# Paged attention with a page merge: key pages stored ahead of value pages, and eight tiles of Q rotated late in place of four

## What was changed

The key chunks of the merge are stored first, in the order of the thirds, and the value chunks behind them; GpSimd issues the gather of the first group's new keys before it waits for a value store. Two chunks of Q (6 and 7) are only summed ahead of the loop and their eight tiles are rotated one in each of eight written-out attention tiles, where before it was one chunk in four tiles. One chunk is rotated ahead of the merge no more: chunks 4 and 5 are rotated behind it. The counts of unused products become 5, 2, 1 and 2, 2, 1, 1 (from 6, 3, 1 and 3, 3, 1, 1).

```diff
-        Q_ORDER = (0, 1, 2, 3, 4, 7, 5, 6)
-        Q_LATE = (7,)
+        Q_ORDER = (0, 1, 2, 3, 6, 7, 4, 5)
+        Q_LATE = (6, 7)
...
             gather_cache(0, *keys[:3])
-            pool.wait_ge(upd_v_stored[ORDER[0]], 16)
-            gather_cache(0, *values[:3])
 
             for j in range(WR):
                 pool.wait_ge(upd_k_stored[j], 16)
             gather_new(0, KG, k_in, upd[0])
+            pool.wait_ge(upd_v_stored[ORDER[0]], 16)
+            gather_cache(0, *values[:3])
...
             rotate_q(3)
-            rotate_q(4)
+            only_sum_q(6)
             only_sum_q(7)
             for i in range(2 * WR):
                 lay_back(i)
+            rotate_q(4)
             rotate_q(5)
-            rotate_q(6)
...
-            for n in range(4):
-                stage(n, n, 0)
+            for n in range(8):
+                stage(n, n % 4, n // 4)
                 rotate_late(n)
-            with dve.Fori(1, NT // 4 - 1) as i:
+            with dve.Fori(2, NT // 4 - 1) as i:
...
-                for i, (kv, j) in enumerate(LAYS):
-                    act.wait_ge(laid, i + 1)
+                for kv, j in ((kv, j) for kv in range(2) for j in ORDER):
+                    act.wait_ge(laid, LAYS.index((kv, j)) + 1)
...
             pe.wait_ge(q_rstd, QC - 1)
-            stay_busy(6, 7)
+            stay_busy(5, 7)
             pe.wait_ge(k_in[0], 32)
-            stay_busy(3, 7)
+            stay_busy(2, 7)
             pe.wait_ge(kt_set, 1)
             stay_busy(1, 7)
...
-                    stay_busy((3, 3, 1, 1)[j], 7)
+                    stay_busy((2, 2, 1, 1)[j], 7)
```

## What the kernel has to compute

```python
x = x + einsum('bct,bcd->bdt', x, L0_weights[cond])
q, k, v = x @ Wq.T, x @ Wk.T, x @ Wv.T            # split into heads
q, k = rope(rms(q, q_scale), pos), rope(rms(k, k_scale), pos)   # pos = kv_lens + 0..31
k_blocks = k_blocks.at[blk, :, off, :].set(k)     # new tokens into the pages of the table
v_blocks = v_blocks.at[blk, :, off, :].set(v)
k_all, v_all = k_blocks[table], v_blocks[table]   # every sequence's pages
scores = where(in_window, einsum('bghtd,bgsd->bghts', q, k_all) * SCALE, -inf)
o = einsum('bghts,bgsd->bghtd', softmax(scores), v_all)
x = x + o @ Wo.T
```

## Where the time went without the edit

| | |
|---|---|
| time, median of 3 runs | 401.62 us (400.43 to 402.1) |
| profiled execution | 402.2 us, span 400.4 us |
| busy in the span | TensorE 347.8, VectorE 344.7, ScalarE 271.2, GpSimd 216.2 us |
| 182 to 206 us of the span | TensorE busy 23.82 of 24.00 us, VectorE 23.53 |
| TensorE, one tile in that stretch (chain of waits) | 187.84 to 195.33 us = 7.49 us |
| granted TensorE clock, share of full speed | 0.75 from 142.1 to 149 us, 1.00 from 149 to 160 us |
| rotation of one Q chunk, VectorE | 105.46 to 110.78 us |
| merge, VectorE | 112.60 to 127.35 us, 0.68 us idle in it |
| gather of new pages, median time to landing between 100 and 155 us | 5.3 us (keys) |

### Profiler output for the unedited kernel

How to read it: one execution, slowest core, us unless ns; L and a number is a source line. 1 busy time by engine, 2 the same in 40 slices (tenths; PEclk the granted TensorE clock), 3 DMA queues, 4 the chain that set the end, 5 groups by cost and what they waited for, 6 DMA issues and landing times.

```text
span 400.4 us, 13122 instructions
## 1 busy us (share of the span) xinstructions
PE 347.8 (87%) x5068; PEld 261.1 (65%) x5068; DVE 344.7 (86%) x650; ACT 271.2 (68%) x870; POOL 216.2 (54%) x238
## 2 busy tenths in 40 slices
PE   0459998999630789999999999999999999999995
PEld 0248787787420235777777777777777777777774
DVE  5994987889999759999998998998999999999832
ACT  1257767664412105987888888888888888888781
POOL 5000587878902136775765775775775775674200
PEclk9999999999965689999999999999999999999999
DMA  5999974472799743234334334343334333332001
GB/s 186 218 412 314 299 242 150 164 255 87 273 381 421 278 143 119 79 93 144 98 112 145 97 101 133 105 121 121 95 103 137 103 111 123 106 117 88 15 28 41
DMA packets 28040, 63.63 MB, mean 159 GB/s; under 512 B 12876, under 2 KB 21996, under 8 KB 23185
## 3 DMA queue, kind: packets, MB, share of 16 engines
q0 software_dynamic: 11760, 33.16, 26.1%
q1 hardware_dynamic: 13280, 23.62, 17.5%
q10 hardware_dynamic: 2976, 6.55, 4.5%
HBM read 93.08 MB, written 21.50 MB: 286 GB/s over the span
## 4 chain that ended last, share of the span: by engine, by line
PE 53%; DMA 19%; issue 9%; POOL 8%; DVE 8%; SPq 1%; ACT 1%; POOLq 0%; DVEq 0%
PE bank L1137 15%; PE bank L1103 11%; PE bank L1147 8%; PE bank L1115 7%; PE bank L1124 7%; POOL new_rows L391 7%; DMA new_rows<-in_k_blocks 7%; DMA arena<-new_rows 5%; PE bank L1095 4%; DMA updated_k<-arena 3%; DVE arena L764 3%; DVE arena L756 2%; PE bank L1076 2%; DMA q_rows<-in_l_w,ints 2%; DMA arena<-updated_k,ints 1%
## 5 line engine op out<-in xcount | busy, mean ns | idle before, releaser
L756 DVE STREAM_TRANSPOSE arena<-arena 128x1024 f32<-128x1024 f32 x64 | 121.3, 1897 | 4.2 <-DMA arena<-updated_k,ints 4.2
L940 ACT ACTIVATE arena<-bank,arena 128x176 f32<-128x176 f32 x256 | 100.0, 407 | 18.3 <-DVE arena L764 17.9
L764 DVE TENSOR_REDUCE arena<-bank 128x2 f32<-128x352 f32 x128 | 59.9, 508 | 21.4 <-PE bank L1103 21.4
L1137 PEld LDWEIGHTS bank<-arena 88*64 88x64 f32 x2048 | 64.9, 138 | 14.6 <-issue 10.6
L1137 PE MATMUL bank<-arena 88*64 88x32 f32 x2048 | 72.0, 224 | 1.2 <-issue 0.2
L947 ACT ACTIVATE arena<-bank 88x512 f32<-88x512 f32 x128 | 69.0, 589 | 1.0 <-PE bank L1115 1.0
L436 POOL TENSOR_SCALAR arena<-consts,small 128x176 f32<-128x176 f32 x32 | 30.1, 941 | 59.7 <-PE bank L1103 59.6
L953 ACT ACTIVATE arena<-bank 88x512 f32<-88x512 f32 x64 | 38.1, 595 | 33.8 <-PE bank L1124 33.7
L391 POOL DMA_INDIRECT new_rows<-arena,ints x32 | 37.2, 1164 | 42.8 <-DMA new_rows<-in_k_blocks 33.3
L940 ACT ACTIVATION_READ_ACCUMULATOR arena<-bank,arena 128x1 f32 x256 | 53.0, 207 | 0.0
L1103 PE MATMUL bank<-arena 32*64 32x176 f32 x1024 | 52.8, 320 | 0.0
(11 more groups left out here) (147 smaller groups left out, 536.0 us busy)
## 6 DMA issues: line engine op xcount, KB each, us to landing
arena<-new_rows SPq DMA_DIRECT2D x3, 2048.0 KB, 12.3
x_res<-in_x SPq DMA_DIRECT2D x4, 1024.0 KB, 8.2
out<-arena SPq DMA_DIRECT2D x32, 128.0 KB, 1.7
updated_k<-arena ACTq DMA_DIRECT2D x3, 1024.0 KB, 9.3
updated_v<-arena ACTq DMA_DIRECT2D x3, 1024.0 KB, 9.5
consts<-in_consts SPq DMA_DIRECT2D x1, 885.5 KB, 5.3
l_rows<-q_rows SPq DMA_DIRECT2D x1, 512.0 KB, 3.1
new_rows<-arena,ints POOLq DMA_INDIRECT x32
```

The source lines that it names most:

```text
L756: dve.transpose(turned[p][:, cols].rearrange("p (g k o) -> p g o k", g=G // 2, o=BLOCK), buf[p][:, cols].rearrange("p (g o d) -> p g o d", ...
L764: ins = dve.tensor_reduce(NMAX[m][:, 2 * r:2 * r + 2], S_PS[2 * c_ + r][:, 0:2 * KEYS].rearrange("p (y k) -> p y k", k=KEYS), AX.X, ALU.min)
L940: ins = act.activation(PR[c_][:, u, :], S_PS[2 * c_ + r][:, KEYS * y:KEYS * (y + 1)], ACT.Exp, bias=NMAX[m][:, u:u + 1], scale=-1.0, accum ...
L1137: ins = pe.matmul(O_PS[c_][64 * x:64 * (x + 1), 64 * y + HD * r:64 * y + HD * (r + 1)], PT[m % 4][0:CH, at_:at_ + 64], VR[n2][0:CH, from_: ...
```

## Forecast, written ahead of the run

The prediction took the hand-over from page merge to attention loop as the bound: second key group 4.4 us earlier, less 2.1 us for added rotations, gives 2.3 us gained and 399.4 us, range 396.8 to 402.2.

## On the chip

Run time went up by 2.1%.

The changed kernel took 415.44 us in the median of 6 runs (408.18 to 435.98), the kernel before 401.28 us (400.43 to 402.1): slower, ratio 1.0209 with a 95% interval of 1.0156 to 1.0262, which is 8.4 us of 401.28. The profiled execution took 411.19 us, span 409.4.

The account below looks back on a forecast made before the run.

Parts of the forecast that it names:

- the path to the first keys: Hand-over from page merge to attention loop: last key store lands near 129 us, not 135.4; first keys turned near 137, not 142.1.
- the bound on the second key group: Gather of its new pages, issued at 147.92 us: about 1 us earlier gains about 4.4 us; unmoved, the gain is 3.1.
- The products: Ahead of the first scores on TensorE: one unused product less takes about 1.35 us off the path.
- The late rotations: One added rotation in each of tiles 4 to 7: VectorE tile of 8.02 us against TensorE's 7.49, costing 2.1 us.
- The rival: Value stores hold up key and second-group gathers: 1.5 us gained, late rotations cost 4.8, about 404.9 us; slower given 0.10.

## Afterwards

### Why the prediction was wrong

It forecast 399.4 us: a start of the second key group that comes 4.4 us earlier, less 2.1 us for the added rotations. (By its own rows the start would come 4.2 us earlier, at 152.2 us, which changes nothing here.) The main cause of the slower result is the new order of page stores and gathers: made alone it took the kernel before from 401.36 to 405.17 us (ratio 1.0091, 1.0069 to 1.0113), and putting it back in the changed kernel halved the loss, from a ratio of 1.0209 to 1.0106. The four added rotations alone gave 403.65 us (1.0054), the fewer products alone 401.5 us (1.0007). Their losses sum to 1.0152, and the rest comes when the parts meet: the new order with the fewer products, without the added rotations, gave 1.0222, where the two alone sum to 1.0098.

- **The step that failed: the path to the first keys.** The prediction took the store of the last key chunk to land at 129 us instead of 135.4, and concluded that the first keys are turned at 137 instead of 142.1. The store did land early, at 129.9 us: issued at 126.0, it took 3.9 us instead of 10.4. The keys were turned at 143.05 us all the same. The gather of new keys also waits for the gather of the same group's old keys, and the prediction left that out. In the kernel before the old keys had landed at 134.2 us, only 1.2 us ahead of the store, so by these rows an earlier store by itself had 1.2 us to give and not 5. In the changed kernel they landed at 136.78 us, since their gather took 11.88 us instead of 9.3, and the new keys were asked for at 137.66 us instead of 136.22. With the order of the stores changed alone that gather took 11.0 us, with the order of the gathers changed alone 9.6; with both orders put back in the changed kernel it took 10.7, so the order of the stores is part of it and not all.
  The time gained ahead of the merge was lost in it: VectorE began it 1.6 us earlier (111.03 us for 112.60) and then waited 2.84 us for the last new rows to be read back.
  The Trainium skill, in the page "DMA: Bandwidth & Descriptors", section "Queues, rings and completion order", says that each DMA engine takes turns between the queues that have work for it. The trace fits this: the gather of old keys, asked for at 124.90 us, landed 6.9 us behind a store of another queue that was issued at 126.0 us, and the next gather of old keys, at 146.10 us with the stores done, took 6.01 us.
- **The step that failed with it: the bound on the second key group.** The prediction said that its gather of new pages comes 1 us earlier, or at worst stays at 147.92 us. It came at 152.88. GpSimd issues its gathers in the program's order, and each new-page gather waits for the old pages to land. Putting the first group's old value pages behind its new keys moved their gather from 127.27 to 139.16 us, and those behind it by about 5 us. The gather order alone gave a ratio of 1.0082, the store order alone 1.0062: either delays this chain. VectorE then waited 1.91 us for the second key group and turned it at 157.73 us instead of 156.41.
- **Left out: TensorE's clock.** The prediction priced the tiles at TensorE's full-clock pace of 7.49 us. In the profile of the changed kernel TensorE stood idle for 2.23 us at 160 us and then, from about 165 us, ran at the lower of its two levels until 178.9 us (32 products in 1.92 us instead of 1.13), which took 5.4 us from it.
  The Trainium skill, in "TensorE: Matmul & The Clock Gate", section "HAM oscillation — how this bites in real kernels", tells of waits for DMA between bursts of products that let the clock fall again. The trace of the changed kernel agrees: the idle time stands behind a gather that landed late. But with the order of before put back in the changed kernel the clock fell too, behind 0.49 us of idle time that no late gather caused.
  The kernel before with only the order of the gathers changed shows a fall with all unused products in place, 1.27 us idle and then a clock of 0.58 from 160 to 170 us, so the cut of the products is not needed for one.
- **The products: mis-sized, and worth nothing.** The prediction gave 1.35 us for one product less ahead of the first scores. From the arrival of the keys to the first scores it took 4.28 us instead of 5.33, both at a clock of 0.75 from 142.1 to 149 us. In the profile with the new order alone the clock was 1.00 there, the four products took 3.70 us, and VectorE needed 3.65 us to turn the keys that the scores wait for as well, so a product less had next to nothing to give. Alone, the cut brought no time that can be measured (1.0007, 0.9985 to 1.0029). Beside the new order it cost: without the added rotations, 1.0222 with both (two runs, at a mean clock of 0.943) against 1.0091 for the order alone (four runs, 0.967 and 0.968).
- **The late rotations: the pace right, the price too low.** A VectorE tile with one took 8.04 us (predicted 8.02), and the added rotations alone lost 2.2 us (interval 0.8 to 3.5). In their profile the output projection of tile 0 came 2.4 us earlier than in the kernel before and that of tile 8 0.8 us later, so four of them took 3.1 us, not 2.1; a short fall of the clock is part of it.
- **The rival** that the prediction named, value stores that hold up the gathers, to 404.9 us, was near the right place: the second group's gather did come late. It was priced as a gain of 1.5 us instead of 4.4, where in truth that group was turned 1.3 us later than before.

What stays open is when the clock falls. Ahead of the falls described here TensorE had stood idle for 0.49 to 2.23 us. But the new order alone left it idle for 0.93 and 0.48 us, 1.40 in all from 160 to 170 us, and its clock stayed at 1.00. With all products put back into the changed kernel it stood idle for 1.04 us ahead of 211.01 us, and the clock stayed at 1.00 from 206 to 230. The same kernel also differs from run to run: with the order of the gathers changed alone, one run took 402.63 us at a mean clock of 0.968 and another 408.33 at 0.951. The 39 runs of the kernel before took 400.01 to 402.91 us, the six of the changed one 408.18 to 435.98. Which idle time is too much was not settled, nor how much of the 1.0209 belongs to the clock.

### What to carry to other kernels

Before moving one transfer forward, list everything that the next step waits for, with the time at which each lands: here another landed only 1.2 us ahead of the store that was hurried, and with the change it landed 2.6 us later than before. Follow an in-order issuer past the one request that is moved: here one gather moved behind another delayed those that came after by about 5 us, and the second group, not the first, set the time. And when TensorE has little idle time to spare, allow for what an added wait of a microsecond can do to its clock, as half clock cost TensorE more here (5.4 us) than the wait itself (2.23 us).

### What the runs showed of the hardware that was not expected

The clock fell behind an idle time as short as 0.49 us (from 153.3 to 160 us, with the order put back; 0.56 granted from 160 to 170), which had seemed too short to matter, and did not fall behind one of 1.04 us (all products put back, 1.00 granted from 206 to 230). And the gather of one group's old key pages took 9.3 and 11.88 us beside the stores, in the kernel before and the changed one, and 6.01 us behind them.
